# Low parts of the context on VectorE alone, loads alone on SyncE's queue, heads 0 and 1 filled from SBUF

## The edit

- `ctx_lo` is made by VectorE alone, a whole chunk in one operation (chunk 0 in two).
- The context has three raw buffers (before: two), and lies in DRAM chunk by chunk, contiguous for each partition. The first 256 columns come in a transfer of their own.
- The stores of `turned` and of the turned queries are issued by ScalarE (before: by SyncE).
- Heads 0 and 1 are copied from `turned` to `kT` chunk by chunk in SBUF; the other heads are loaded from `kT_parts` after all stores.
- GpSimd fills `kT`, `qT` and `bk3` with zeros at the start; the key bias is prepared in 3 rows.
- Some small results (`amax` of six chunks, `qmax`, `vcol`, the scaled queries) lie in a free part of the PSUM bank `pq` (before: SBUF).
- Layer norm and query work come a chunk later in the order; folding of `bp` and `wps` moves from before the attention into heads 8 and 9.

```diff
@@ SyncE
             def load(c):
-                if c >= 2:
-                    sp.wait_ge(lo0_ready, c - 1)
-                    sp.wait_ge(lo1_ready, c - 1)
-                sp.dma_start(ctxc[:, c % 2, :, 0:width(c)],
-                             ctx_view[:, :, c * KC:c * KC + width(c)]).then_inc(ctx_in[c % 2], 16)
+                if c >= RAW:
+                    sp.wait_ge(lo_ready, c - RAW + 1)
+                w = width(c)
+                sp.dma_start(ctxc[c % RAW][:, :, 0:w],
+                             io["ctx"][c * D * KC:c * D * KC + D * w].rearrange("(p k n) -> p k n", p=P, k=KD)
+                             ).then_inc(ctx_in[c % RAW], 16)
+            def near(c):
+                if c == 0:
+                    sp.wait_ge(made, 4)
+                sp.wait_ge(turned_taken, c + 1)
+                w = width(c)
+                for u in range(NEAR):
+                    sp.dma_start(kT[0:QR, u, c * KC:c * KC + w],
+                                 turned[u * HD:(u + 1) * HD, c % 2, :, 0, 0:w]).then_inc(near_in[c % 2], 16)
...
-            for c in range(2, NC):
+            for c in range(RAW, NC):
                 load(c)
                 if c >= 4:
-                    store(c - 4)
+                    near(c - 4)
...
-            for u in range(2):
-                load_head(u, 0, HEADW)
-            for c in range(NC - TAILS, NC):
...
-            load_head(1, HEADW)
-            for u in range(2, 4):
+            for c in range(NC - 4, NC):
+                near(c)
+            for b in range(2):
+                sp.wait_ge(stored[b], 16 * len(range(b, NC, 2)))
+            for u in range(2, 5):
                 load_head(u)
@@ GpSimd
-            def split_low(c):
-                pool.wait_ge(hi_ready, c + 1)
-                pool.tensor_tensor(ctx_lo[:, c % CTXS, 1, 0:width(c)], ...).then_inc(lo1_ready, 1)
+            pool.memset(bk3[:, :].bitcast(U32), 0).then_inc(made, 1)
+            pool.memset(qT[:, :, :].rearrange("p a n -> p (a n)").bitcast(U32), 0).then_inc(made, 1)
+            pool.memset(kT[:, :, :].rearrange("p a n -> p (a n)").bitcast(U32), 0).then_inc(made, 1)
@@ ScalarE
+            def store(c):
+                act.wait_ge(turned_taken, c + 1)
+                act.dma_start(kT_d[:, :, :, c * KC:c * KC + width(c)].rearrange("g p t n -> p t g n"),
+                              turned[:, c % 2, :, :, 0:width(c)]).then_inc(stored[c % 2], 16)
...
                 if 1 <= c < NC - 2:
                     take_turned(c if c > 1 else 0)
+                    store(c if c > 1 else 0)
@@ VectorE
             def split_low(c):
                 dve.wait_ge(hi_ready, c + 1)
-                nc.vector.tensor_tensor(ctx_lo[:, c % CTXS, 0, 0:width(c)], ctxc[:, c % 2, 0, 0:width(c)],
-                                        ctx_hi[:, c % CTXS, 0, 0:width(c)].bitcast(F32), ALU.subtract).then_inc(lo0_ready, 1)
+                at = slice(0 if c else D, width(c))
+                nc.vector.tensor_tensor(ctx_lo[:, c % CTXS, :, at], ctxc[c % RAW][:, :, at],
+                                        ctx_hi[:, c % CTXS, :, at].bitcast(F32), ALU.subtract).then_inc(lo_ready, 1)
...
+                peak = amax_near if 5 <= c < NC - 1 and c != 7 else amax
...
+                kst.then(nc.vector.tensor_reduce(peak[:, 0:n * H], ph, AX.X, ALU.max, apply_absolute_value=True))
+                kst.then(nc.vector.tensor_scalar(scale[:, 0:n * H], peak[:, 0:n * H], 1.0 / 127.0, QMIN, ALU.mult, ALU.max))
@@ operands
-        "ctxT": g["ctx_2048"].reshape(NK, D).T,
+        "ctx": np.concatenate([ctx[a:a + KC].T.reshape(KD, P, -1).transpose(1, 0, 2).reshape(-1) for a in range(0, NK, KC)]),
```

More of the change, by code:

```diff
@@ L31 @@
 LASTW = NK - (NC - 1) * KC
-TAILS = 3
-HEADW = (NC - TAILS) * KC
+RAW = 3
+NEAR = 2
 PARTS = 3
@@ L51 @@
 PIECE = 2 * EG * I
-ZEROS = 6
 EARLY, LATE = 7, 8
@@ L55 @@
 BEFORE = 4
+SPARE = 8
 SETS = 9
@@ L199, in program @@
             kept[n] for n in ("wp", "wps", "bp", "gates", "tgates", "router", "qT"))
[L200 to L203, removed]
+        turned, h, hT, wq, bq, qf, qint, qturn, qscale, qinv = (
+            pre[n] for n in ("turned", "h", "hT", "wq", "bq", "qf", "qint", "qturn", "qscale", "qinv"))
+        early = turned[0:PARTS, 1].rearrange("p a b n -> p (a b n)").bitcast(F32)
+        bk, bkr, bkl = (early[:, n * D:(n + 1) * D] for n in range(3))
+        ctxc = [pre[f"ctxc{n}"] for n in range(RAW)]
+        ctx_hi, ctx_lo, kq, kr1 = (pre[n] for n in ("ctx_hi", "ctx_lo", "kq", "kr1"))
         klo = [pre["klo0"], pre["klo1"]]
@@ L225, in program @@
             sem(n) for n in ("x_in", "wk_in", "wv_in", "bk_in", "bv_in", "q_in", "ffn_in"))
-        ctx_in = [sem("ctx_in0"), sem("ctx_in1")]
+        ctx_in = [sem(f"ctx_in{n}") for n in range(RAW)]
+        first_in, hi_first, lo_first = sem("first_in"), sem("hi_first"), sem("lo_first")
         made = sem("made")
@@ L244, in program @@
         heads_in = [sem("heads_in0"), sem("heads_in1")]
-        tails_in = [sem(f"tails_in{n}") for n in range(TAILS)]
+        near_in = [sem("near_in0"), sem("near_in1")]
         scored, copied, max_ready, bias_ready, exped = (
@@ L346, in load_weights @@
                     sp.dma_start(w[0:I, KD, 0:D], io["shared_down"]).then_inc(w_in[g], 16)
[L348 to L350 removed]
+            sp.dma_start(wkv[:, :, 0:D], io["Wkv"][0]).then_inc(wk_in, 16)
+            first = io["ctx"][0:D * KC].rearrange("(p k n) -> p k n", p=P, k=KD)
+            sp.dma_start(ctxc[0][:, :, 0:D], first[:, :, 0:D]).then_inc(first_in, 16)
+            sp.dma_start(bk, io["bkv"][:, 0:D].broadcast_to([PARTS, D])).then_inc(bk_in, 16)
+            sp.dma_start(ctxc[0][:, :, D:KC], first[:, :, D:KC]).then_inc(ctx_in[0], 16)
             sp.dma_start(ident[:, :], io["eye"]).then_inc(bk_in, 16)
[L352 removed]
             load(1)
[L354 removed]
+            sp.dma_start(wkv[:, :, D:2 * D], io["Wkv"][1]).then_inc(wv_in, 16)
             sp.dma_start(bv[:, :], io["bv"]).then_inc(bv_in, 16)
             sp.dma_start(x[:, :], io["x"]).then_inc(x_in, 16)
+            load(2)
             sp.dma_start(wq[:, :, :], io["Wq"].rearrange("(k p) n -> p k n", p=P)).then_inc(q_in, 16)
             sp.dma_start(bq[:, :], io["bq"].broadcast_to([P, D])).then_inc(q_in, 16)
[L359 removed]
+            for c in range(RAW, NC):
                 load(c)
                 if c >= 4:
[L362 removed]
+                    near(c - 4)
                 if c == 8:
[L364 to L367, removed]
                     for dst, src in ((wp[:, :, :], io["Wp"].rearrange("(k p) n -> p k n", p=P)),
@@ L456, in _ @@
                 pool.tensor_scalar(out, values, inverse, 0.0, ALU.mult, ALU.add).then_inc(v_rounded_pool, 1)
[L457 to L463, removed]
             for b in range(2):
                 pool.wait_ge(stored[b], 16 * len(range(b, NC, 2)))
-            for i in range(1, TAILS):
-                pool.wait_ge(tails_in[i], 16 * PARTS)
+                pool.wait_ge(near_in[b], 16 * NEAR * len(range(b, NC, 2)))
             for n, pair in enumerate(VPAIRS):
@@ L475, in _, with fold_gate, scale_wp @@
                                        1.0, 0.0, ALU.mult, ALU.add).then_inc(v_unpacked, 1)
+            def fold_gate():
+                pool.wait_ge(ffn_in, 16 * 5)
+                pool.wait_ge(tanhs, 1)
+                nc.gpsimd.tensor_scalar(bp[:, :], bp[:, :], tgates[:, 0:1], 0.0, ALU.mult, ALU.add).then_inc(xb_ready, 1)
+                pool.wait_ge(xb_ready, 1)
+                nc.gpsimd.tensor_tensor(bp[:, :], bp[:, :], x[:, :], ALU.add).then_inc(xb_ready, 1)
+            def scale_wp():
+                for k in range(KD):
+                    pool.tensor_scalar(wps[:, k, :], wp[:, k, :], sv[:, k:k + 1], 0.0, ALU.mult, ALU.add).then_inc(wps_ready, 1)
             pool.wait_ge(v_rounded_act, 3)
@@ L552, in _ @@
                     take_turned(1)
+                    store(1)
                 take_v(c)
+                if c == 1:
+                    act.wait_ge(hT_turned, 1)
+                    nc.scalar.copy(hT[:, :, :].rearrange("p k n -> p (k n)"), pq[:, 0:D]).then_inc(hT_ready, 1)
                 if c + CTXS < NC:
                     split_high(c + CTXS)
-                if c == 5:
+                if c == 6:
                     act.wait_ge(q_turned, 1)
@@ L559, in _ @@
                                    pq[:, 0:P].bitcast(BF16)).then_inc(q_taken, 1)
+                    act.wait_ge(q_taken, 1)
+                    for part in range(PARTS):
+                        act.dma_start(qT_d[:, :, part, :].rearrange("g p n -> p g n"),
+                                      qturn[:, :, :]).then_inc(q_stored, 16)
                 if c == NC - 3:
@@ L675, in project_k, with keys @@
                 out = pk if c else pk_first
-                for i in range(tiles(c)):
+                def keys(i):
                     at = slice(i * P, (i + 1) * P)
@@ L680, in project_k, with add_bias @@
```

(87 more changed lines are left out.)

126 lines of the change are left out of this document (55 added, 71 removed).

## What the kernel has to compute

```python
x = x + tanh(g_xattn) * xattn(layernorm(x), ctx)
x = x + tanh(g_ffn) * moe_ffn(layernorm(x))      # 64 experts, top 8, and a shared one
# xattn: 16 heads of 16
q = x @ Wq + bq;  k, v = split(ctx @ Wkv + bkv)
q = fq_sym(q / 4, per row and head);  k = fq_sym(k, per row and head)
v = fq_sym(v, per column, over all context rows)
attn = fq_unsigned(softmax(q @ k.T), per row)
out = (attn @ v) @ Wp + bp
# fq_sym: s = max|x| / 127;  round(x / s) * s
```

## Where the time went without the edit

| | before |
|---|---|
| time, median of 3 (lowest to highest) | 328.22 us (327.36 to 329.08) |
| the profiled execution: its time, and span of its slowest core | 328.02 us, 325.9 us |
| busy in the span: TensorE, VectorE, ScalarE, GpSimd | 263.4, 268.4, 212.1, 207.1 us |
| first score copy on VectorE begins | 131.00 us |
| busy in 154 to 252 us: VectorE, ScalarE, of 98 us | 97.32, 95.53 us |
| busy in 252 to 326 us: TensorE, VectorE, of 74 us | 64.24, 49.78 us |

### One profiled run, no edit

The page is one execution under the profiler, slowest core; times in us unless marked ns, Lnnn a source line. Parts: engine busy times, 40 slices in busy tenths (PEclk is TensorE's granted clock), DMA queues, the critical chain, the costliest instruction groups (busy, mean ns, idle before and its releaser), DMA issues.

```text
span 325.9 us, 6041 instructions; the slowest of 8 cores (316.4 to 325.9 us)
## 1 busy us (share of the span) xinstructions
PE 263.4 (81%) x2374; PEld 204.8 (63%) x2394; DVE 268.4 (82%) x457; ACT 212.1 (65%) x228; POOL 207.1 (64%) x149
## 2 busy tenths in 40 slices
PE   0659997899949999655788888888888768999996
PEld 0548786788848887332355555555555557878885
DVE  0787996999477998965999999999999996686641
ACT  2423434614153445992999999999999967676632
POOL 0428874775646666949788888778888881362321
PEclk9989999979978999995999999999999975999999
DMA  7740099963997249377488887745551019940000
GB/s 147 199 129 2 9 157 208 200 170 65 174 186 201 97 112 186 105 138 105 82 181 184 181 203 210 172 78 95 86 100 27 0 31 306 403 142 19 0 2 17
DMA packets 22044, 41.63 MB, mean 128 GB/s; under 512 B 3584, under 2 KB 16080, under 8 KB 21248
## 3 DMA queue, kind: packets, MB, share of 16 engines
q1 hardware_dynamic: 22016, 41.25, 56.7%
HBM read 30.95 MB, written 10.16 MB: 126 GB/s over the span
## 4 chain that ended last, share of the span: by engine, by line
DVE 43%; PE 31%; DMA 14%; ACT 6%; issue 3%; SPq 3%; POOL 0%; DVEq 0%; ACTq 0%; POOLq 0%
DVE s L1044 29%; DMA ctxc<-in_ctxT 9%; PE pacc L919 4%; PE pk L84 3%; PE pk L85 2%; PE pk L86 2%; DMA kT_parts<-turned 2%; DMA kT<-kT_parts 2%; PE pgu L86 2%; PE pgu L84 2%; PE pgu L85 2%; PE pv L86 2%; PE pv L84 2%; PE pv L85 2%; ACT e L585 2%
## 5 line engine op out<-in xcount | busy, mean ns | idle before, releaser
L1044 DVE TENSOR_SCALAR_CACHE_REDUCE s<-ps 128x1024 f32<-128x1024 f32 (+2 forms) x112 | 117.9, 1106 | 6.2 <-PE ps L776 6.2
L486 POOL TENSOR_SCALAR pT<-words 128x2048 bf16<-128x2048 uint8 (+1 forms) x56 | 86.8, 1575 | 20.5 <-ACT words L593 20.5
L585 ACT ACTIVATE e<-s,bias,sq 128x6404 uint8<-128x6404 f32 x15 | 85.9, 5725 | 8.2 <-DVE bias L1035 8.2
L776 PE MATMUL ps<-kT,qT 128*128 128x512 bf16 (+1 forms) x188 | 57.9, 382 | 26.4 <-DVE s L1044 11.9
L776 PEld LDWEIGHTS ps<-kT,qT 128*128 128x128 bf16 x208 | 13.4, 98 | 46.6 <-DVE s L1044 27.9
L523 ACT ACTIVATE vT<-pv,bv 128x512 f32<-128x512 f32 (+1 forms) x25 | 15.7, 675 | 41.4 <-PE pv L86 41.4
L430 POOL TENSOR_TENSOR kr<-kq 128x1024 f32<-128x1024 f32 (+1 forms) x13 | 24.3, 1869 | 27.7 <-DVE kq L994 27.6
L84 PE MATMUL pk<-wkv_hi,ctx_hi 128*128 128x256 f32 x94 | 32.8, 349 | 6.3 <-DVE kint L987 6.3
L814 PEld LDWEIGHTS po<-v,pT 128*128 128x128 bf16 (+1 forms) x832 | 27.5, 97 | 10.7 <-DVE pT L1066 2.7
L797 PE MATMUL pw<-ident,e 128*128 128x128 f32 x192 | 30.2, 282 | 3.0 <-ACT e L610 1.7
L797 PEld LDWEIGHTS pw<-ident,e 128*128 128x128 f32 x192 | 24.5, 145 | 12.8 <-ACT e L610 2.3
(11 more groups left out here) (183 smaller groups left out, 631.3 us busy)
## 6 DMA issues: line engine op xcount, KB each, us to landing
w<-in_experts SPq DMA_DIRECT2D x16, 768.0 KB, 7.9
kT_parts<-turned SPq DMA_DIRECT2D x12, 768.0 KB, 7.6
kT<-kT_parts SPq DMA_DIRECT2D x14, 600.4 KB, 6.4
ctxc<-in_ctxT SPq DMA_DIRECT2D x12, 512.0 KB, 9.2
kT<-kT_parts SPq DMA_DIRECT2D x2, 480.0 KB, 7.0
wkv<-in_Wkv SPq DMA_DIRECT2D x2, 256.0 KB, 7.0
kT_parts<-turned SPq DMA_DIRECT2D x1, 390.0 KB, 7.4
ctxc<-in_ctxT SPq DMA_DIRECT2D x1, 260.0 KB, 4.0
```

The costliest lines, as they stand in the source:

```text
L486: nc.gpsimd.tensor_scalar(*unpacking(u % 2, g), 1.0, 0.0, ALU.mult, ALU.add).then_inc(unpacked, 1)
L585: nc.scalar.activation(e8[:, u % 2, :], s[:, u % 2, :], ACT.Exp, bias=bias[:, u % 2:u % 2 + 1], scale=sq[:, u:u + 1], accum_out=sums[:, u: ...
L776: mm = nc.tensor.matmul(ps[:, piece_buffer(u, c), b - a:b - a + m], qT[:, u, :], kT[:, u % 2, b:b + m], start=True, stop=True)
L1044: nc.vector.tensor_scalar(s[:, j, a:a + w], ps[:, piece_buffer(u, c), 0:w], 1.0, None, ALU.mult, ALU.max, accum_out=smax[:, j, c:c + 1]).t ...
```

## Forecast, written ahead of the run

The key stage was taken as bound by VectorE handling chunks in turn, TensorE nearly keeping pace, plus context waits. Gains of 11, 4 and 5 us made 20, less 2 for mutual waits and ScalarE: 310 us predicted, range 302 to 320.

## Timing with the edit

The kernel now needs 3.5% less time.

The changed kernel took 317.74 us (median of 5 runs, 316.24 to 322.48) against 329.08 us before (median of 5, 327.36 to 330.78): ratio 0.9654, 95% interval 0.9592 to 0.9716. The profiled execution took 316.24 us, its slowest core 314.4 us. Runs in which the cores of one die were held back by a lower TensorE clock are left out of the ratios, and the profiled execution of the changed kernel is one of them: in its key stage cores 4 to 7 were granted 0.93 to 0.95 of the full clock and cores 0 to 3 all of it, so its medians of eight cores are rather long than short.

The account below looks back on a forecast made before the run.

Parts of the forecast that it names:

- both engines at about 7.9 us per chunk: Key stage: VectorE and TensorE should both need about 7.9 us per chunk, against periods of 8.9 us before.
- 0.6 us for each of six `kscale`: Key stage, VectorE: reading PSUM in six chunks was estimated to save 0.6 us each, from a mean of 835 ns.
- what VectorE's operations leave of a period as mostly such waits: Key stage: VectorE's operations fill 7.5 us of each 8.9 us period; the rest is mostly waiting for context.
- the big stores, the third buffer and the contiguous source: Context loads: three buffers, contiguous source and an SP queue without big stores remove most load waits; no separate size given.
- the predicted 1.3 to 2.0: Key stage, VectorE: a whole low split should take 1.3 to 2.0 us, about 0.8 more per chunk than before.
- Eleven periods at 1.0 us less give 11: Key stage, first to last chunk maximum: eleven periods, each 1.0 us shorter, gain 11 us.
- a start of 4: Start of the kernel: loading half a chunk first and deferring h gains about 4 us.
- Heads 0 and 1 straight from SBUF, and stores issued earlier, remove the two stalls, about 5.: First score heads: stalls of 2.83 and 3.09 us go, through SBUF copies and earlier stores for head 2; about 5 us.
- less 2: Deduction of 2 us: TensorE and VectorE wait on each other through the single pk buffer, and ScalarE loses its pause.
- as predicted: Later stages: the 98 us of scores behind the first heads and the 74 us end should stay.
- The strongest counter-case: ScalarE blocks behind a busy queue, whole splits stretch to 2 us, periods reach 9.4: about 332 us; slower overall had chance 0.06.

Follow-up runs that it names:

- the whole loads' side undone: Changed kernel with two raw buffers, transposed source, and stores of chunks 0 to 8 and of the queries on SyncE between loads: 320.72 us, ratio 0.9624.

## Review

### Why the prediction was right about the direction and 8 us too low

The main cause of the gain is the key stage, and two things share it: VectorE's own work became shorter, mostly through small results kept in PSUM, and VectorE waits less for the context. From the third amax (VectorE's maximum of a chunk of keys, the first step of each chunk's period) to the last, ten periods, the median of the cores fell from 87.1 to 80.1 us, 8.0 us per chunk, and on the best core TensorE is busy for 75.55 of 77.32 us: the stage now runs close to TensorE's own time. The prediction saw a stage in which VectorE's work and waits for the context set the pace with TensorE close behind, and expected both engines at about 7.9 us per chunk after the change. The period came out so, in part by luck: it had VectorE's work rise from 7.5 to about 7.9 us per chunk, and on the best cores it fell from 8.0 to 7.3 (79.99 and 73.48 us in ten periods, work on the queries included).

The two parts can be told apart by taking VectorE's waits for `ctx_hi` (the context's high part, which ScalarE makes as soon as a load is there) off each core's ten periods, which is rough, as a wait can hide other work. What is left has a median of 81.9 us before, 78.3 after, 81.9 with the small results back in SBUF, and 75.3 to 78.0 in each of the eight other kernels that were run. The waits themselves had a median of 7.3 us before and 1.8 after.

- VectorE's small operations on PSUM. Put back in SBUF, the ten periods took 82.4 us, and no core came below 81.8 (77.3 with them in PSUM), though VectorE hardly waited there; 1.2 us more came behind the last amax. The prediction counted 0.6 us for each of six `kscale`, but that operation gave only about 1.5 us in all: on the best cores its ten took 4.53 us in SBUF and 3.05 with six of them in PSUM. The 8.22 us of the kernel before fell to 4.53 without PSUM, for a reason that no run isolates (GpSimd was busy for 59.88 us there and for 41.83 in this kernel). What the prediction did not count are two operations of the queries: `sq` took 1.60 us from SBUF and 0.17 from PSUM, `qint` 1.87 and 0.42.
- Shorter waits for the context. The one wait in the queue of the loads that lengthened the stage when it was put back alone was that for the turned queries. Before, SyncE stood 9.6 us for them (the row of waits below), the next context load left at 80.28 us, and VectorE idled 5.66 us for it. (The prediction took what VectorE's operations leave of a period as mostly such waits; on that core 8.7 of 14.3 idle us in the eleven periods were, and 5.2 were for TensorE.) With these three stores put back on SyncE the waits had a median of 8.5 us and the ten periods took 87.2 us again, a little of it through a lower TensorE clock behind the stall (without the waits 78.0 us are left, against 76.7 with the whole loads' side undone). The prediction had named the big stores, the third buffer and the contiguous source; each of these undone alone left the ten periods at 80.7 to 81.5 us, within the 2 us by which this stage scatters between runs that do not touch it. So the prediction had the right wait, the context, and did not name the hold-up that cost most when put back alone.

  Waits of SyncE's queue, kernel before (who, for whom: us in total, times, longest):

```profile
SPq L366 <- ACT qturn L558: 9.6, 1, 9.6
```

- The whole low split on VectorE took 1.69 us on average, inside the predicted 1.3 to 2.0. Giving half of it back to GpSimd shortened VectorE's work, but left the ten periods at 82.1 us and the kernel at 321.92 us, with waits for the context of 7.7 us (loads then wait for GpSimd too). On the one core with short waits in that kernel the ten periods took 78.09 us against 77.32: no gain from the shorter split.

Open: undoing the whole loads' side at once, the wait for the queries included, gave 82.3 us and not 87. So what that wait costs depends on what else is in flight, and how the 7 us divide exactly is not shown: no kernel had both the loads' side and the small results undone.

Two terms of the sum were mis-sized.

- "Eleven periods at 1.0 us less give 11", with a start of 4 beside it. In medians of the cores the start gave 4.1 us at the second amax (5.7 at the first), but the eleven periods together gave 3.3 (95.0 to 91.7): ten gave 7, and the first grew from 8.2 to 11.6 us. The layer norm, which used to run before the first amax, now runs between the second and the third; its last two operations alone take 1.16 and 1.95 us there, and VectorE never pauses in that period. The prediction counted the deferral as a gain at the start and forgot to charge it where it went. That is read from the timeline; the deferral was not undone in a run.
- "Heads 0 and 1 straight from SBUF, and stores issued earlier, remove the two stalls, about 5." Both stalls went, but heads 0 to 2 together fell only from 29.6 to 28.3 us by the sums of the medians (28.9 to 28.4 when each core's three are added first): head 0 grew from 7.4 to 12.7. Its last two pieces wait for small copies from `turned` which share the DMA engines with the two last stores (768 and 390 KB) that ScalarE starts just ahead. With these stores left out head 0 took 8.5 us, heads 1 and 2 7.6 each, the three 23.6 instead of 28.4, and the kernel 313.09 us against the 317.74 of the changed kernel: this is the missing 5. With the stores put behind the copies instead, head 0 took 8.5 us again, but head 2's load then waited for the stores, head 1 took 14.1 us, and the kernel 320.97: the stores' time has to go somewhere between the last chunk and head 2.

By the prediction 4 + 11 + 5 less 2 made 18 us. Measured by medians of the cores: 4.1 at the start, 3.3 in the eleven periods, 0.8 up to the first score copy and 1.3 in the first three heads, 9.5 together. Head 3 starts 9.9 us earlier (median of the cores 156.7 to 146.7), and from there to the end nothing changed, as predicted (165.6 us in both). The times fell by 11.3 us; they are those of the slowest core. The strongest counter-case, ScalarE blocking behind a busy queue, did not come about: on the slowest core its stores take about 0.6 us each to issue.

The Trainium skill, "DMA: Bandwidth & Descriptors", section "Issuing engines are not separate DMA queues", says that transfers started by ScalarE, SyncE or GpSimd run on the same 16 engines and interleave. By that rule a queue of their own does not protect the small copies from ScalarE's stores, and the traces agree: 6.4 us to landing with the stores under way, 1.9 without.

### What to carry to other kernels

Compare cores that hardly wait with each other first: they show what the engine's own work costs, which a median hides under waits. Small operations of a full VectorE are worth moving to PSUM when GpSimd works beside it; count all of them, not only the one that recurs in each chunk. A queue that holds loads stands still for every wait in it; here the wait for one small result computed late, put back alone, cost more than a buffer, the layout or the big stores did. Where work is deferred to shorten a start, charge it to the period that it moves into, if the engine is full there. Small copies that the next stage waits for should not follow large stores into the DMA engines; count the bytes between the last producer and the first consumer, since putting the stores behind the copies here only moved that time.

### What the runs showed of the hardware that was not expected

VectorE and GpSimd stop each other for whole operations. Timeline of GpSimd, slowest core of the changed kernel:

```profile
46.23 1.89 POOL L422 TENSOR_TENSOR klo<-kr 128x1024 bf16<-128x1024 f32 x1
...
86.60 1.89 POOL L419 TENSOR_TENSOR kr<-kq 128x1024 f32<-128x1024 f32 x1 [2.96 <-DVE kq L1025]
88.57 2.75 POOL L422 TENSOR_TENSOR klo<-kr 128x1024 bf16<-128x1024 f32 x1
```

And of VectorE:

```profile
65.01 1.24 DVE L963 TENSOR_TENSOR ctx_lo<-ctxc,ctx_hi 128x1024 fp32r<-128x1024 f32 x1
...
87.63 1.94 DVE L963 TENSOR_TENSOR ctx_lo<-ctxc,ctx_hi 128x1024 fp32r<-128x1024 f32 x1
```

VectorE's whole split from 87.63 us takes 1.94 instead of 1.24: it ends at 89.57, 1.1 us after `kr` on GpSimd does (86.60 + 1.89 = 88.49). GpSimd's next operation, which takes 1.89 us at 46.23, takes 2.75. Small operations of VectorE with their input in PSUM keep their time: `kscale` took 0.22 us in all six chunks from PSUM and 0.19 to 0.86 from SBUF. The Trainium skill, "SBUF — State Buffer", section "Who interferes with whom", says that the two engines share a pair of ports as an exclusive lock, and that an operation of VectorE with two SBUF inputs contends with a GpSimd operation that reads SBUF; of VectorE's two-port modes it says that the one that comes second blocks fully. These rows, of an operation with two SBUF inputs, fit such a full stop within 0.2 us: each of the two is late by about what it would have to wait.

A late load cost clock as well as time, on seven of the eight cores of one kernel. Busy time in stretches of 4 us, core 7 of the kernel with the three stores of the queries back on SyncE (PE, PEld, DVE, ACT, POOL busy, granted clock, DMA):

```profile
88.00:92.00 4.00, 2.71 (x12) 1.86 (x10) 0.00 (x0) 0.00 (x0) 1.38 (x1) 1.00 0.45 155
92.00:96.00 4.00, 0.00 (x0) 0.00 (x0) 1.17 (x2) 2.25 (x2) 0.00 (x0) 0.72 0.54 151
96.00:100.00 4.00, 3.27 (x26) 3.07 (x27) 3.86 (x6) 3.30 (x5) 0.00 (x0) 0.50 0.70 135
...
108.00:112.00 4.00, 4.00 (x31) 3.83 (x30) 2.72 (x4) 1.69 (x2) 3.65 (x2) 0.81 0.63 144
```

TensorE was busy for 2.71 of 4 us and then for none, and when it worked again it was granted 0.50, the 1.2 GHz level, from 96 to 100 us; from 108 us on it had 0.81. On the slowest core of the kernel before, TensorE was busy for 1.64 of the 4 us from 88 on, and the clock was 0.67 and 0.50 in the next two stretches. So low a mean clock went with this edit: in each of the eleven executions of that kernel two to eight cores had a mean clock of 0.88 or less, and in the 13 of the kernel before on the same chip no core was below 0.93.

The same three small stores lengthened the ten periods to 87.2 us when only they stood in the loads' queue, and to 82.3 when the big stores stood there too, with two buffers and the transposed source. The held-up load left at 82.39 instead of 85.24 us and landed in 8.0 instead of 10.2; a big store came behind it there, and ahead of it in the other kernel. That is one core of each run, and that the order of the large store and the late load makes the difference is not shown.
